# A layer kernel with attention and MoE: q and k transposed one step sooner, list scheduling from the last QKV matmul on

## What was changed

The stack transposes of tile t are issued at step t + 1 (one of the three ahead of the last QKV matmul, two behind the next x transpose), early score units follow a step sooner, on bank 7, in slots between the QKV chunks, and the loops end with the last tile's QKV matmuls. From there on the scheduler's lists hold the stacks of tiles 6 and 7, the highs and lows of tile 7 and the copies of v too, and the scheduler picks the bank of each ring item that becomes free first. The probability buffers are laid out in another order, so that two of them don't share memory with the rotated tiles. The scheduler's models of the added items are left out here.

```diff
@@ -66,23 +66,23 @@
 
 def early_plan():
 
-    plan = []
-    for step in range(3, TT + 1):
-        if step == TT:
-            plan.append((step, ("t0", 0)))
-        units = [("u", 0, u) for u in range(NU) if UNITS[u][1] == step - 3]
-        if step == TT:
-            units = EARLIER[4:] + units
-        if step == TT - 1:
-            EARLIER.extend(units)
-            units = units[:4]
-        plan += [(step, item) for item in units]
+    plan, queue = [], []
+    for step in range(2, TT):
+        ready = [("u", 0, u) for u in range(NU) if UNITS[u][1] == step - 2]
+        for slot in range(-1, DC):
+            if slot == 0:
+                queue += ready
+            if step == TT - 2 and slot == -1:
+                plan.append((step, slot, ("t0", 0)))
+            elif queue:
+                plan.append((step, slot, queue.pop(0)))
     return plan
 
 
 def stream_items():
 
-    items = [("u", 0, u) for q in range(LAST_Q - 1, TT) for u in range(NU) if UNITS[u][1] == q]
+    items = [("u", 0, u) for q in range(QPH, TT) for u in range(NU) if UNITS[u][1] == q]
+    items = [item for item in items if item not in BEFORE]
     for g in range(KVH):
         follow = [("u", g + 1, u) for u in range(NU)] if g + 1 < KVH else []
         if follow:
@@ -92,22 +92,14 @@
     return items
 
 
-STACK_BANK = [4 + j % 2 for j in range(3 * (TT - 1))] + [6] * 3
-EARLIER = []
 EARLY = early_plan()
+BANK_OF, BEFORE = {}, {}
+for _n, (_, _, _item) in enumerate(EARLY):
+    BANK_OF[_item] = 7
+    BEFORE[_item] = EARLY[_n - 1][2] if _n else None
 STREAM = stream_items()
-BANK_OF, BEFORE, RANK = {}, {}, {}
-_last, _turn = {}, 0
-for _step, _item in EARLY + [(TT + 1, item) for item in STREAM]:
-    _bank = 7
-    if _step >= TT:
-        _bank = BANKS[_turn % 3]
-        _turn += 1
-    BANK_OF[_item] = _bank
-    BEFORE[_item] = _last.get(_bank)
-    _last[_bank] = _item
-    if _item[0] == "u":
-        RANK[_item] = len(RANK)
+STACK_BANK = {(t, j): 4 + (3 * t + j) % 2 for t in range(TT - 1) for j in range(3)}
+RANK = {item: n for n, item in enumerate(item for item in [item for _, _, item in EARLY] + STREAM if item[0] == "u")}
 PER_BATCH = len(RANK)
 
 
@@ -116,22 +108,26 @@
     LAT, DRAIN, ROWS = 0.06, 0.17, 2.1
     FAR = 1e9
     pe, act, pool = [], [], []
...
+    read, rotated = 2.2, 3.2
     stq = [(g, i, p) for g in range(KVH) for i in range(NP) for p in range(2)]
...
+    vq = list(range(KVH))
     finq = [(0, 1)] + [(g, half) for g in range(1, KVH) for half in range(2)]
-    stackq = [0, 1, 2]
+    stackq = [(t, j) for t in (TT - 2, TT - 1) for j in range(3)]
+    lows = {TT - 2: 0.0}
...
-    held = {bank: None for bank in BANKS}
-    vcopy = {0: 0.0, 1: 0.0}
+    held = {0: None, 1: None, 7: EARLY[-1][2]}
...
@@ -244,6 +273,8 @@
             at = now["pe"]
             if g or i:
                 at = max(at, ex.get(before(stq[0]) + (p,), FAR) + LAT)
+            else:
+                at = max(at, stacked.get((TT - 2, 2), FAR) + LAT if p else read + LAT)
             if p == 0 and i in (0, HALF1):
                 at = max(at, rows.get(("t1" if i else "t0", g), FAR) + LAT)
             choices.append((at, 3, "st"))
...
             if i == HALF1:
                 at = max(at, copied.get((g, 0), FAR) + LAT)
...
@@ -367,7 +402,7 @@
-        pr = [sb(f"pr{k}", [P, REP, HALF], f32, wa) for k in range(SLOTS)]
+        pr = {k: sb(f"pr{k}", [P, REP, HALF], f32, wa) for k in (2, 3, 0, 1)}
         wa.close()
@@ -643,14 +678,17 @@
                         last = pe.transpose(ps[:, XTB, c * P:(c + 1) * P], xn[t % 2][:, c * P:(c + 1) * P], id_f[:])
                     last.then_inc(xt_done, 1)
 
-                def qkv_chunk(t, c):
+                def qkv_wide(t, c):
                     n = TT * b + t
-                    acc = bank2(t % 2)
                     if c == 0:
                         pe.wait_ge(xt_copied, n + 1)
                         if t >= 2:
                             pe.wait_ge(qkv_read, n - 1)
-                    pe.matmul(acc[:, 0:512], xT[t % 2][:, c, :], wqkv_sb[:, c, 0:512], start=c == 0, stop=c == DC - 1)
+                    pe.matmul(bank2(t % 2)[:, 0:512], xT[t % 2][:, c, :], wqkv_sb[:, c, 0:512],
+                              start=c == 0, stop=c == DC - 1)
+
+                def qkv_rest(t, c):
+                    acc = bank2(t % 2)
                     last = pe.matmul(acc[:, 512:NQKV], xT[t % 2][:, c, :], wqkv_sb[:, c, 512:NQKV],
                                      start=c == 0, stop=c == DC - 1)
                     if c == DC - 1:
@@ -661,10 +699,12 @@
                     if j == 0:
                         pe.wait_ge(low_ready, n + 1)
                     if t == TT - 1:
-                        pe.wait_ge(stack_copied, 3 * n + j)
-                    elif 3 * t + j >= 2:
-                        pe.wait_ge(stack_copied, 3 * n + j - 1)
-                    bank = psh[STACK_BANK[3 * t + j]]
+                        free_bank(("s", t, j))
+                        bank = psh[BANK_OF["s", t, j]]
+                    else:
+                        if 3 * t + j >= 2:
+                            pe.wait_ge(stack_copied, 3 * n + j - 1)
+                        bank = psh[STACK_BANK[t, j]]
                     for i in range(8):
                         if j < 2:
                             src = stk_q[t % 2][:, 16 * j + 2 * i:16 * j + 2 * i + 2, :, :].rearrange("p h k d -> p (h k d)")
@@ -681,6 +721,8 @@
                             pe.wait_ge(qkv_read, TT * b + TT - 1)
                     elif held[0] == "u":
                         pe.wait_ge(sc_reduced, PER_BATCH * b + RANK[held] + 1)
+                    elif held[0] == "s":
+                        pe.wait_ge(stack_copied, 3 * (TT * b + held[1]) + held[2] + 1)
                     else:
                         pe.wait_ge(maxT_copied, 2 * (KVH * b + held[1]) + (held[0] == "t1") + 1)
@@ -726,20 +768,28 @@
                     else:
                         max_transpose(items[0], BANK_OF[items[0]])
 
+                def early(s, slot):
+                    for step, place, item in EARLY:
+                        if step == s and place == slot:
+                            ring([item])
+
                 x_transpose(0)
-                for s in range(TT + 1):
-                    early = [item for step, item in EARLY if step == s]
-                    for c in range(DC):
-                        if s < TT:
-                            qkv_chunk(s, c)
-                        if s >= 2 and c < 3:
-                            stack_transpose(s - 2, c)
-                        if early and (c >= 1 or s == TT):
-                            ring([early.pop(0)])
+                for s in range(TT):
+                    early(s, -1)
+                    for c in range(DC - 1):
+                        qkv_wide(s, c)
+                        qkv_rest(s, c)
+                        early(s, c)
+                    qkv_wide(s, DC - 1)
+                    early(s, DC - 1)
+                    if 1 <= s < TT - 1:
+                        stack_transpose(s - 1, 0)
+                    qkv_rest(s, DC - 1)
                     if s + 1 < TT:
                         x_transpose(s + 1)
-                    for item in early:
-                        ring([item])
+                    if 1 <= s < TT - 1:
+                        stack_transpose(s - 1, 1)
+                        stack_transpose(s - 1, 2)
 
 
                 def outputs(g, i):
@@ -751,8 +801,6 @@
-                        if g == 0:
-                            pe.wait_ge(stack_copied, 3 * TT * (b + 1))
                     if i == HALF1:
@@ -970,7 +1018,8 @@
                 def copy_stack(t, j):
                     n = TT * b + t
                     act.wait_ge(stack_done, 3 * n + j + 1)
-                    src = psh[STACK_BANK[3 * t + j]].rearrange("p (h j) -> p h j", j=P)
+                    bank = BANK_OF["s", t, j] if t == TT - 1 else STACK_BANK[t, j]
+                    src = psh[bank].rearrange("p (h j) -> p h j", j=P)
                     dst = (qT[:, t // QPH, 8 * j:8 * j + 8, t % QPH * P:(t % QPH + 1) * P] if j < 2 else kT[:, :, t * P:(t + 1) * P])
                     act.activation(dst, src, ACT.Copy).then_inc(stack_copied, 1)
@@ -994,33 +1043,30 @@
                     act.activation(mT[half][:], psh[BANK_OF[item]][0:32, 0:P], ACT.Copy).then_inc(maxT_copied, 1)
 
                 copy_xT(0)
-                for s in range(TT + 1):
-                    if s == 2:
-
-                        act.wait_ge(rows_sent, b + 1)
-                        for k in range(2):
-                            act.wait_ge(x1_out[k], 16 * (TT // 2 * b + 1))
-                            act.wait_ge(ysh_out[k], 16 * (TT // 2 * b + 1))
+                for s in range(TT):
+                    if s == TT - 2:
+                        copy_maxT(("t0", 0))
                     if s == 4:
                         with act.If(b < 1):
```

(188 more changed lines are left out.)

10 lines of the change are left out of this document (7 added, 3 removed).

## The computation

```python
q = (x @ Wq).reshape(B, S, N_HEADS, HEAD_DIM).transpose(0, 2, 1, 3)
k = (x @ Wk).reshape(B, S, N_KV_HEADS, HEAD_DIM).transpose(0, 2, 1, 3)
v = (x @ Wv).reshape(B, S, N_KV_HEADS, HEAD_DIM).transpose(0, 2, 1, 3)
q = _apply_rope(q, cos, sin)
k = _apply_rope(k, cos, sin)
...
scores = jnp.einsum('bhqd,bhkd->bhqk', q, k) / jnp.sqrt(jnp.float32(HEAD_DIM))
scores = jnp.where(causal[None, None], scores, neg)
probs = jax.nn.softmax(scores.astype(jnp.float32), axis=-1).astype(x.dtype)
out = jnp.einsum('bhqk,bhkd->bhqd', probs, v)
```

## Where the time went without the edit

| | us |
|---|---|
| median of three runs | 2321.15 |
| lowest, highest | 2276.16, 2345.15 |
| the profiled execution's own time | 2279.39 |
| its span | 2277.3 |
| TensorE busy | 1951.4 (86%) |
| VectorE busy | 1315.9 (58%) |
| ScalarE busy | 1040.4 (46%) |
| GpSimd busy | 716.4 (31%) |
| mean granted TensorE clock | 0.924 |

### Profiler output for the unedited kernel

The page is one execution under the profiler, slowest core; times in us unless marked ns, Lnnn a source line. Parts: engine busy times, 40 slices in busy tenths (PEclk is TensorE's granted clock), DMA queues, the critical chain, the costliest instruction groups (busy, mean ns, idle before and its releaser), DMA issues.

```text
span 2277.3 us, 41702 instructions
## 1 busy us (share of the span) xinstructions
PE 1951.4 (86%) x12707; PEld 973.2 (43%) x12707; DVE 1315.9 (58%) x2831; ACT 1040.4 (46%) x1568; POOL 716.4 (31%) x985
## 2 busy tenths in 40 slices
PE   6989979988999798989997989899979699999920
PEld 3434325544333354543433645334346354444410
DVE  4588835645898265468982645688736312222248
ACT  2557753334677433456773335567733222222200
POOL 2212213622222145212221552122215422222247
PEclk9899989997899899979998999799989899999965
DMA  2122322310000122100001210000002299999977
GB/s 85 55 94 95 116 97 108 143 58 6 7 16 12 34 99 77 29 6 12 12 12 42 75 50 19 6 12 12 16 28 75 93 309 340 331 327 334 333 238 278
DMA packets 108130, 232.81 MB, mean 102 GB/s; under 512 B 24423, under 2 KB 24423, under 8 KB 107920
## 3 DMA queue, kind: packets, MB, share of 16 engines
q1 hardware_dynamic: 81072, 191.07, 24.1%
q0 software_dynamic: 24576, 35.07, 6.4%
q10 hardware_dynamic: 2272, 4.06, 0.5%
HBM read 141.59 MB, written 126.48 MB: 118 GB/s over the span
## 4 chain that ended last, share of the span: by engine, by line
PE 57%; DVE 12%; issue 11%; DMA 8%; POOL 4%; ACT 3%; DVEq 2%; POOLq 1%; SPq 1%; ACTq 0%
PE ps L759 10%; DVE rmax L1212 8%; PE ps L698 8%; PE ps L653 6%; DMA gx<-dispatch_scratch 5%; PE ps L898 5%; PE ps L845 4%; PE ps L779 4%; PE ps L930 3%; PE ps L871 3%; PE ps L654 3%; PE ps L884 2%; PE ps L673 2%; POOL dispatch_scratch L1534 2%; PE ps L705 2%
## 5 line engine op out<-in xcount | busy, mean ns | idle before, releaser
L1212 DVE TENSOR_REDUCE rmax<-ps 128x1 f32<-128x512 f32 (+3 forms) x1280 | 732.4, 632 | 188.1 <-PE ps L708 113.5
L1038 ACT ACTIVATE pr<-ps 128x1024 f32<-128x1024 f32 (+3 forms) x768 | 585.7, 812 | 242.0 <-PE ps L779 235.8
L698 PE MATMUL ps<-kT,qT 48*128 48x512 f16 (+3 forms) x1536 | 396.5, 349 | 34.4 <-DVE rmax L1212 24.2
L759 PE MATMUL ps<-pr,v_ones 128*32 128x512 f32 (+3 forms) x3072 | 348.0, 528 | 7.6 <-POOL pr L1488 4.3
L1488 POOL TENSOR_SCALAR_AFFINE_SELECT pr<-pr 128x512 f32<-128x512 f32 x256 | 161.6, 636 | 505.8 <-ACT pr L1038 504.2
L779 PE MATMUL ps<-qT,kT 50*128 50x512 f16 (+3 forms) x1536 | 303.6, 346 | 16.3 <-ACT pr L1038 7.6
L698 PEld LDWEIGHTS ps<-kT,qT 48*128 48x128 f16 x1536 | 123.0, 94 | 344.5 <-DVE rmax L1212 284.0
L1534 POOL DMA_INDIRECT dispatch_scratch<-x,slot_i x192 | 190.1, 990 | 69.6 <-issue 69.6
L898 PE MATMUL ps<-gu_sb,gxT 128*128 128x384 f32 x512 | 190.0, 495 | 0.0
L705 PE MATMUL ps<-above,sel 64*128 64x128 bf16 x1024 | 189.6, 226 | 0.0
L1553 POOL DMA_INDIRECT acc_scratch<-eo,etok x64 | 98.6, 1540 | 279.5 <-DVE eo L1351 269.7
(11 more groups left out here) (149 smaller groups left out, 2534.7 us busy)
## 6 DMA issues: line engine op xcount, KB each, us to landing
gu_sb<-w_gu_dram SPq DMA_DIRECT2D x64, 768.0 KB, 6.3
dn_sb<-w_dn_dram SPq DMA_DIRECT2D x64, 384.0 KB, 8.4
dispatch_scratch<-blank SPq DMA_DIRECT2D x8, 2308.0 KB, 8.7
gx<-dispatch_scratch SPq DMA_DIRECT2D x64, 288.5 KB, 5.0
xin<-x_dram SPq DMA_DIRECT2D x32, 256.0 KB, 2.7
acc_scratch<-blank SPq DMA_DIRECT2D x32, 256.0 KB, 2.1
xres<-x_dram SPq DMA_DIRECT2D x32, 256.0 KB, 3.1
x_scratch<-x SPq DMA_DIRECT2D x32, 256.0 KB, 2.0
```

Of the source, the lines that this page charges most:

```text
L698: last = pe.matmul(o, qT[r:r + SROWS, half, 2 * g + h // 2, q % QPH * P:(q % QPH + 1) * P], kT[r:r + SROWS, g, kh * HALF:kh * HALF + w], s ...
L759: last = pe.matmul(ps[32 * h:32 * h + 32, 6, c0:HALF], v_ones[g % 2][:, kt, :], pr[i % SLOTS][:, h, 0:HALF - c0], start=kt == 0, stop=kt = ...
L1038: act.activation(pr[i % SLOTS][:, 2 * pair:2 * pair + 2, 0:HALF - c0], ps[:, 2 + 2 * pair:4 + 2 * pair, 0:HALF - c0], ACT.Exp, scale=facto ...
L1212: dve.tensor_reduce(dst[:, heads[0] % 2, heads[0] // 2:heads[0] // 2 + n, q % QPH], ps[:, BANK_OF[item], 0:n * w].rearrange("p (h k) -> p ...
```

## Measured

The edit cost 0.98% of the run time.

Over 42 runs each the changed kernel takes 2320.24 us at the median, the kernel before 2298.17 us. The ratio is 1.0098 (95% interval 1.0070 to 1.0127): about 1% slower, some 22 us, within 2%. Executions of one kernel fall into a faster and a slower group some per cent apart, so every ratio here compares the faster ones, and traces are compared stage by stage. The profiled execution of the changed kernel spans 2279.6 us.

The account below looks back on a forecast made before the run. The prediction took TensorE to set the pace in tile preparation and to wait at a slow clock in the hand-over. 8 us a batch, 32 in four, plus 9 us for a high median gave 2280 us, range 2232 to 2322.

Parts of the forecast that it names:

- Covering the wait for xT: QKV tile preparation: two stack transposes behind each x transpose cover the 0.6 us wait in seven steps, about 4 us a batch.
- what was given back: Tile preparation: rotate, highs and lows must finish within a step; half of the 4 us given back, 2 us left.
- The hand-over: Between last QKV matmul and steady attention: about 16 us a batch wasted by idle time and slow clock, 6 counted won.
- Sum: 8 us a batch: Tile preparation and hand-over to attention together: 8 us a batch, 32 us in four, or 1.4%; no arithmetic added.
- The rival named: TensorE waits 2 us at new stack transposes, six steps a batch, clock falls: 2350 us; over 2% slower: 0.05.
- The base: Whole kernel before: three times from 2276 to 2345 us, median lies high, counted for another 9 us.

## Afterwards

### Why the prediction was wrong

The forecast was 8 us a batch won, which makes the time 1.4% lower, and 2280 us in all; measured was 2320 us and 1.0% more than before, ratio 1.0098. The 2320 us lie inside the range given, 2232 to 2322, but the change cost time where it was to win some.

**Main cause.** The hand-over from the QKV tiles to attention did get shorter, by 7.0 to 8.0 us a batch, 30.9 us in four. It was paid back in two places that the forecast took to be unchanged. First, the row maxima of the first half of the queries moved a step ahead, and TensorE now waits 3.5 us in step 6 (of eight, counted from 0) of batches two to four for maxima that stand behind a GpSimd drain of 4.09 us; its next matmuls then run at half clock. With an extra drain in idle time of GpSimd in step 2 the preparation of the third batch fell from 77.7 to 72.8 us, 14.8 us in three batches. Second, the rewritten scheduler lets the score units, which VectorE reduces to row maxima, run further and further ahead of the transposed scores that make the outputs: in group 6 of the eight head groups, at its half, 30 of the next group's 40 units are issued, where the kernel before held 16. With the old lists from group 1 on, attention behind the hand-over took 17.9 us less in four batches and the kernel 0.9982 of the time before the change; with a cap on that lead alone it took 0.9948. With the drain and the old lists together it took 0.9854 (95% interval 0.9799 to 0.9908), faster than before: the hand-over gain is real, and these two losses had hidden it.

**Covering the wait for xT: right, with another reason for what was given back.** Forecast was 4 us won a batch, because two stack transposes behind each x transpose fill the time in which ScalarE copies xT, and half of it given back to rotate, highs and lows. In the third batch five of the seven waits are gone and two remain, 4.3 us before and 1.4 after; 1.1 us came back as four waits of 0.28 us in which a score unit waits for the copy of kT, and 0.18 us as a wait for the lows. In the first batch, which has no drain gap, TensorE's idle time in the preparation fell from 5.2 to 3.5 us, while five more score units were done in it, so that it took 1.8 us more for work taken out of the hand-over.

**The hand-over: right, and rather low.** Forecast was that 6 us of the 16 wasted between the last QKV matmul and steady attention would go, as work is done earlier and both idle time and slow clock shrink; measured 7.0 to 8.0. In the third batch the mean granted clock was 0.74 before and after, and what got shorter is the work and the waiting; in the other three the clock rose as well, from 0.66, 0.62 and 0.62 to 0.75, 0.74 and 0.74.

**"Sum: 8 us a batch": the step that failed.** It added up what the change does where it was aimed and put the rest at nothing because the change adds no arithmetic. The rest measured 4.9 us in the preparation of each of three batches, and 17.9 us in attention behind the hand-over over four batches. But an operation that is moved ahead uses up the slack between its producer and its reader, and a scheduler that is edited rewrites every list. Both could be seen before: the kernel before already had the 4.09 us gap on GpSimd, with only 4.0 us between the maxima being ready and their transpose, and the lists can be printed and the lead counted without a run.

**The rival named: right in direction, wrong in place.** It had TensorE wait 2 us at each new stack transpose for rotate, highs and lows. The trace of the third batch shows that wait once, 0.18 us at the first one. The wait that cost time was for row maxima, and at least as much was lost in attention (17.9 us against 14.8).

**The base.** 9 us of the forecast came from the median of three runs before, 2321 us, being taken as high. It was: 42 runs give 2298. This put the forecast lower and did not turn its sign.

How large the loss is also varies. From group 2 to the last output the changed order took 157.2 to 158.5 us in its own trace and up to 161.5 in those with one GpSimd instruction added in step 2, where the stretch behind the last reduction ran at a mean granted clock of 0.81 instead of 1.00 with the same instructions; the old lists took 154.6. The Trainium skill, "TensorE: Matmul & The Clock Gate", Part 1, says that the clock is one of two levels, set by how busy the engine has been of late. The traces agree on the levels: 0.81 is a mean of stretches at 1.00 and 13.7 us at 0.50. On the cause they don't decide: before the clock fell TensorE had been busy 8.66 of 11.61 us, just as much as over the same time in the trace of the changed kernel, where the clock stayed at 1.00. It remains open what share of the 22 us lies in this. The 5.4 us more between attention and the next batch go with the clock too: that stretch took 137.9 us at a clock of 0.97 and 140.0 us at 0.94 within the kernel before, and 140.1 to 140.7 us at 0.94 in the changed one. What sets the clock there is open.

### What to carry to other kernels

Before something is moved ahead, look at who reads it and how long it had lain ready: slack that is used up turns a free gap on a side engine into a wait of the main one. When a list scheduler is changed at one point, compare its lists everywhere, and count how far one stream runs ahead of the other: work that can run beside other work should last to the end. One rule that held the lead to an even pace turned a kernel that took 1.0098 of the time before into one that took 0.9948 (interval up to 0.9999).

### What the runs showed of the hardware

The first `drain` on GpSimd after the indirect dispatch DMAs of a batch leaves a gap of 4.09 to 4.10 us, in every batch that follows such DMAs and in all six traces without an extra drain, though some 50 us and many other GpSimd instructions lie between. The first batch, ahead of which there are none, has no gap, and the later drains at the same place in the source leave 0.13 to 0.45 us. A cast put in some 30 us ahead left the gap where it was, in two kernels; a drain put in there took it away, in two kernels. No run leaves the DMAs out, and what the drain does in that time was not seen.

The same instructions behind the last reduction took 31.25 us at a granted clock of 1.00 and 35.19 us at a mean of 0.81, of which 13.7 us were at 0.50. Both occur within one execution: with the drain added early the first batch took 35.20 us and the other three 31.26.

The same 1437 matmuls, at the same mean clock of 0.99, covered 145.52 us of TensorE's time where the score units ran out early and 140.22 us where they lasted.
